# Reordering ScalarE copies, residual adds and the expert-count matmuls in the cross-attention stage of a decoder layer

### Which function is being tuned?

```python
x = x + self_attention(layernorm(x))                 # 16 heads of 8, 4 key/value heads
x = x + cross_attention(ctx, layernorm(x), ctx)      # 16 heads of 64, causal
x = x + moe(layernorm(x))
# cross_attention
q, k, v = queries @ Wq, keys @ Wk, values @ Wv
scores = where(tril, q @ k.T / sqrt(64), -1e30)
out = softmax(scores) @ v @ Wo
# moe
gate_probs = softmax(x @ Wg + bg)
_, top_idx = top_k(gate_probs, 2)
selected = gate_probs * expert_mask                  # normalised to sum 1
out = sum over experts of selected * (gelu(x @ W1 + b1) @ W2 + b2)
```

### What does the change do?

On ScalarE, in slot 0, the cast of the transposed input (`xT_hi`) and the exponential of the routing (`expd`) go ahead of the copy of the q fill; the exponential formerly stood behind the copy of the v fill. In slot 2 the copy of `r_xT` goes ahead of the copy of the k fill. On VectorE the residual adds move from slots 2 and 0 to the ends of slots 1 and 3. On TensorE the two matmuls that count tokens by expert go to `ps_m` and stand behind the probability transposes of slot 1; the wait on `placing` that stood ahead of the last probability transpose of slot 2 goes to later users of `ps_m`.

```diff
--- before.py
+++ after.py
@@ -715,21 +715,26 @@
                     wait(act, S["pv_product"], n - 3)
                     nc.scalar.copy(pT[:, u % 2, :, :].rearrange("p a n -> p (a n)"), ps_pt[:, :]).then_inc(S["p_copied"], 1)
 
+                if u == 0 and live(s + 2, STEPS):
+                    wait(act, S["transposed"], s + 3)
+                    nc.scalar.copy(xT_hi[:, par, :], ps_m[:, 0:TOK]).then_inc(S["xT_hi"], 1)
+                if u == 0 and live(s - 3, STEPS):
+
+                    wait(act, R["shifted"], s - 2)
+                    nc.scalar.activation(expd[:, :, :].rearrange("p t e -> p (t e)"),
+                                         shifted[:, :, :].rearrange("p t e -> p (t e)"), ACT.Exp).then_inc(R["exp"], 1)
                 if live(s + 1, STEPS):
                     wait(act, S["fill"], f + 1)
                     nc.scalar.copy(q_all[:, 1 - par, 2 * u:2 * u + 2, :].rearrange("p j n -> p (j n)"), ps_p[u % 2][:, :])\
                       .then_inc(S["filled"], 1)
-                if u == 0 and live(s + 2, STEPS):
-                    wait(act, S["transposed"], s + 3)
-                    nc.scalar.copy(xT_hi[:, par, :], ps_m[:, 0:TOK]).then_inc(S["xT_hi"], 1)
+                if u == 2 and live(s - 2, STEPS):
+
+                    wait(act, R["transposed"], s - 1)
+                    nc.scalar.copy(r_xT[:, :], ps_m[:, 0:TOK]).then_inc(R["xT_copied"], 1)
                 if live(s + 1, STEPS):
                     wait(act, S["fill"], f + 2)
                     nc.scalar.copy(k_all[:, 1 - par, 2 * u:2 * u + 2, :].rearrange("p j n -> p (j n)"),
                                    ps_p[(u + 1) % 2][:, :]).then_inc(S["filled"], 1)
-                if u == 2 and live(s - 2, STEPS):
-
-                    wait(act, R["transposed"], s - 1)
-                    nc.scalar.copy(r_xT[:, :], ps_m[:, 0:TOK]).then_inc(R["xT_copied"], 1)
                 if live(n, 4 * STEPS):
                     wait(act, S["lowered"], n + 1)
                     wait(act, S["normalised"], n - 1)
@@ -741,11 +746,6 @@
                     wait(act, S["pv_product"], 4 * s + 2 * (u // 2) - 2)
                     nc.scalar.copy(v_all[:, 1 - par, u // 2, 512 * (u % 2):512 * (u % 2) + 512], ps_p[u % 2][:, :])\
                       .then_inc(S["filled"], 1)
-                if u == 0 and live(s - 3, STEPS):
-
-                    wait(act, R["shifted"], s - 2)
-                    nc.scalar.activation(expd[:, :, :].rearrange("p t e -> p (t e)"),
-                                         shifted[:, :, :].rearrange("p t e -> p (t e)"), ACT.Exp).then_inc(R["exp"], 1)
                 if u == 3 and live(s - 2, STEPS):
 
                     if live(s - 4, STEPS):
@@ -771,6 +771,8 @@
 
             def slot(s, par, u):
                 n = 4 * s + u
+                if u == 0 and live(s - 2, STEPS):
+                    wait(dve, S["residual"], TPS * (s - 1))
                 def normalise():
                     if live(n - 1, 4 * STEPS):
                         old = (u - 1) % 2
@@ -797,19 +799,12 @@
                 if u % 2:
                     maximum()
                 normalise()
-                tile = {2: TPS * (s - 1), 0: TPS * (s - 2) + 1}.get(u)
-                if tile is not None and live(tile, TILES):
-                    wait(dve, S["out_product"], tile + 1)
-                    row = tile_of_x(tile)
-                    nc.vector.tensor_tensor(row, ps_m[:, 0:P], row, ALU.add).then_inc(S["residual"], 1)
                 if u == 2 and live(s + 3, STEPS):
                     for t in range(TPS):
                         ins = nc.vector.bn_stats(stats[:, 1 - par, t, :], tile_of_x(TPS * (s + 3) + t))
                     ins.then_inc(S["stats"], 1)
                 if u == 2 and live(s + 3, STEPS):
                     dve.wait_ge(S["stats"], s + 4)
-                if u == 0 and live(s - 2, STEPS):
-                    wait(dve, S["residual"], TPS * (s - 1))
                 if u % 2 == 0:
                     maximum()
                 if u == 1 and live(s - 2, STEPS):
@@ -849,7 +844,7 @@
                     r, q = s - 3, 1 - par
 
                     wait(dve, R["counted"], r + 1)
-                    nums = ps_st[0][:, 0:2 * TPS * E].rearrange("p (w t e) -> p w t e", w=2, t=TPS)
+                    nums = ps_m[:, 0:2 * TPS * E].rearrange("p (w t e) -> p w t e", w=2, t=TPS)
                     for t in range(TPS):
                         chain("placing", 6, r, t, tt(filled[:, t + 1, :], filled[:, t, :], nums[:, 1, t, :], ALU.add))
                     chain("placing", 6, r, 2, tt(place[:, :, :], filled[:, 0:TPS, :], nums[:, 0, :, :], ALU.add))
@@ -897,6 +892,12 @@
                                                       mean_var[:, 1 - par, t, 0:1], rstd[:, 1 - par, t:t + 1],
                                                       ALU.subtract, ALU.mult)
                     ins.then_inc(S["xn"], 1)
+                tile = {1: TPS * (s - 1), 3: TPS * (s - 1) + 1}.get(u)
+                if tile is not None and live(tile, TILES):
+                    wait(dve, S["out_product"], tile + 1)
+                    row = tile_of_x(tile)
+                    nc.vector.tensor_tensor(row, ps_m[:, 0:P], row, ALU.add).then_inc(S["residual"], 1)
+
             def body(s, par):
                 for u in range(4):
                     slot(s, par, u)
@@ -971,11 +972,18 @@
                     for a in range(4):
                         if a == 3 and r == 0 and live(n, 4 * STEPS):
                             wait(pe, S["lowered"], n)
-                            if u == 2:
-                                wait(pe, R["placing"], 6 * (s - 3) + 3)
                         ins = nc.tensor.transpose(ps_pt[:, a * P:(a + 1) * P],
                                                   probs[:, r, 2 * a:2 * a + 2, :].rearrange("p b k -> p (b k)"), ident[:, :])
                     ins.then_inc(S["p_transposed"], 1)
+                if u == 1 and live(s - 3, STEPS):
+
+                    wait(pe, R["mask"], s - 2)
+                    wait(pe, S["xT_lo"], cap(s + 3, STEPS))
+                    wait(pe, S["residual"], cap(TPS * (s - 1), TILES))
+                    by_expert = taken[:, :, :].rearrange("p t e -> p (t e)")
+                    nc.tensor.matmul(ps_m[:, 0:TPS * E], tri[:, :], by_expert, start=True, stop=True)
+                    nc.tensor.matmul(ps_m[:, TPS * E:2 * TPS * E], ones[:, :], by_expert, start=True, stop=True)\
+                      .then_inc(R["counted"], 1)
                 if live(n - 3, 4 * STEPS):
 
                     owner, tile, old = ((1 - par, 0), (1 - par, 1), (1 - par, 1), (par, 0))[u] + (1 - r,)
@@ -1007,14 +1015,6 @@
                         ins = nc.tensor.matmul(ps_st[h0][:, :], ident_r[:, :], later_keys[:, :, :].rearrange("p a k -> p (a k)"),
                                                start=False, stop=True, skip_group_check=True)
                     ins.then_inc(S["scores"], 1)
-                if u == 1 and live(s - 3, STEPS):
-
-                    wait(pe, R["mask"], s - 2)
-                    wait(pe, S["lowered"], cap(n, 4 * STEPS))
-                    by_expert = taken[:, :, :].rearrange("p t e -> p (t e)")
-                    nc.tensor.matmul(ps_st[0][:, 0:TPS * E], tri[:, :], by_expert, start=True, stop=True)
-                    nc.tensor.matmul(ps_st[0][:, TPS * E:2 * TPS * E], ones[:, :], by_expert, start=True, stop=True)\
-                      .then_inc(R["counted"], 1)
                 if live(s + 1, STEPS):
                     q_or_k_fill(s, par, u, 0)
                 if u == 0 and live(s + 2, STEPS):
@@ -1029,6 +1029,7 @@
 
                     wait(pe, R["xn"], s - 1)
                     wait(pe, S["residual"], cap(TPS * (s - 1) + 1, TILES))
+                    wait(pe, R["placing"], cap(6 * (s - 3) + 3, 6 * STEPS))
                     for tile in range(TPS):
                         ins = nc.tensor.transpose(ps_m[:, tile * P:(tile + 1) * P], r_xn[:, par, tile, :], ident[:, :])
                     ins.then_inc(R["transposed"], 1)
@@ -1041,6 +1042,7 @@
                         wait(pe, R["sorted"], 2 * (s - 2) + 1)
                     else:
                         wait(pe, S["xT_lo"], cap(s + 3, STEPS))
+                        wait(pe, R["placing"], 6 * (s - 3) + 3)
                     for c in range(8):
                         ins = nc.tensor.matmul(ps_m[:, 0:P], oT[:, t, c // 2, c % 2, :, :].rearrange("p b q -> p (b q)"),
                                                wo[:, c, :], start=(c == 0), stop=(c == 7))
```

### What does the profiler show before the change?

One profiled execution on the slowest core, in us unless ns is written; L12 is line 12 of the kernel. 1 busy time (PEld: TensorE's weight loads), 2 busy tenths in 40 slices (PEclk: granted clock), 3 DMA queues, 4 the chain that ended last, 5 costly groups with the idle time before them and its releaser, 6 DMA issues. The chain is left out here.

```text
span 810.0 us, 25063 instructions
## 1 busy us (share of the span) xinstructions
PE 666.4 (82%) x8867; PEld 588.9 (73%) x8867; DVE 573.5 (71%) x1642; ACT 449.7 (56%) x990; POOL 261.6 (32%) x354
## 2 busy tenths in 40 slices
PE   3788888888649999999999999999661499999930
PEld 2666666667438888888888888888550499999930
DVE  4677877876555777888888888977744367777715
ACT  3465655655326766666666666666420377777720
POOL 3122122122021112333333333332224057777640
PEclk9799999999859999999999999999985599999975
DMA  8101001001124000000000000000004122222109
GB/s 269 36 15 28 20 19 26 19 19 27 29 68 206 9 9 16 21 18 20 20 20 20 20 20 20 13 14 15 16 14 86 47 72 75 72 73 70 53 8 311
DMA packets 45433, 39.11 MB, mean 48 GB/s; under 512 B 14768, under 2 KB 41009, under 8 KB 45120
## 3 DMA queue, kind: packets, MB, share of 16 engines
q1 hardware_dynamic: 34704, 26.86, 11.6%
q0 software_dynamic: 4544, 8.47, 3.4%
q10 hardware_dynamic: 6128, 3.02, 1.4%
HBM read 24.48 MB, written 14.76 MB: 48 GB/s over the span
## 5 line engine op out<-in xcount | busy, mean ns | idle before, releaser
L1132 POOL DMA_INDIRECT results_by_token<-ex_y,ex_dest x78 | 79.8, 1023 | 25.3 <-issue 22.9
L1243 PE MATMUL ex_o<-ex_w_now,ex_hT 128*128 128x128 f32 x624 | 75.7, 275 | 0.0
L791 DVE TENSOR_REDUCE ca_neg_max<-ca_st 128x8 f32<-128x512 f32 x64 | 43.3, 677 | 44.3 <-PE ca_st L1007 26.1
L1243 PEld LDWEIGHTS ex_o<-ex_w_now,ex_hT 128*128 128x128 f32 x624 | 72.9, 192 | 0.0
L676 POOL DMA_INDIRECT rows_by_expert<-ro_rows,ro_place_u x64 | 63.6, 994 | 22.6 <-issue 22.3
L365 DVE TENSOR_REDUCE sa_z<-sa_ps_s 128x8 f32<-128x512 f32 x64 | 43.3, 676 | 38.9 <-PE sa_ps_s L463 37.9
L1045 PE MATMUL ca_m<-ca_wo,ca_oT 128*128 128x128 f32 x512 | 65.4, 283 | 2.3 <-DVE ro_logits L879 2.3
L1232 PE MATMUL ex_h<-ex_xT_hi,ex_w_now 128*128 128x256 f32 x312 | 63.2, 300 | 1.7 <-DVE ex_xT_lo L1204 1.7
L1156 ACT ACTIVATE ex_hT<-ex_h,ex_b_now 128x256 f32<-128x256 f32 x156 | 61.7, 473 | 5.0 <-PE ex_h L1232 4.5
L1045 PEld LDWEIGHTS ca_m<-ca_wo,ca_oT 128*128 128x128 f32 x512 | 62.4, 198 | 2.5 <-issue 2.5
L720 ACT COPY ca_q<-ca_p 128x512 f32<-128x512 f32 x64 | 37.6, 588 | 47.0 <-PE ca_p L946 46.9
(11 more groups left out here) (198 smaller groups left out, 2022.9 us busy)
## 6 DMA issues: line engine op xcount, KB each, us to landing
ex_rows<-rows_by_expert SPq DMA_DIRECT2D x39, 130.0 KB, 2.2
w<-in_ff_w SPq DMA_DIRECT2D x2, 2048.0 KB, 9.9
co_both<-results_by_token SPq DMA_DIRECT2D x8, 512.0 KB, 8.1
ca_keys<-in_ctxT SPq DMA_DIRECT2D x16, 128.0 KB, 2.1
out_x<-x_sb ACTq DMA_DIRECT2D x8, 256.0 KB, 6.2
results_by_token<-ex_y,ex_dest POOLq DMA_INDIRECT x78
sa_scratch_even<-sa_att SPq DMA_DIRECT2D x32, 32.0 KB, 1.6
sa_attT<-sa_scratch_even SPq DMA_DIRECT2D x8, 128.0 KB, 2.1
```

Of the source, the lines that this page charges most:

```text
L791: nc.vector.tensor_reduce(neg_max[:, u % 2, :], scores, axis=AX.X, op=ALU.max, negate=True)\
L1132: nc.gpsimd.indirect_dma_start(result_dram, at, y[:, q, h, :], None, bounds_check=TOPK * BATCH * SEQ - 1, oob_is_err=False)\
L1243: ins = nc.tensor.matmul(ps_o[q][:, h * P:(h + 1) * P], hT[:, q, c, h * P:(h + 1) * P], w2_now[:, (slot - 1) % SLOTS, c, :], start=(c == 0 ...
```

### What were the times without the change?

| | before |
|---|---|
| median of the runs, us | 807.64 |
| lowest and highest, us | 805.58, 811.86 |
| the profiled execution: time, span, us | 811.86, 810.0 |
| PE / DVE / ACT / POOL busy | 82% / 71% / 56% / 32% |

### What did the forecast say?

TensorE was taken to bound the stage; 1.35 us lost less 0.5 gained is 0.85 us a step, about 10 over 12 steps, less perhaps 1 in the drain: 807.6 + 9.5, about 817 us, 80% range 804 to 824.

### Did it help?

New time over old: 1.0586, so slower.

The changed kernel took 855.51 us (median of four runs, 855.02 to 857.21) against 808.02 us before in the same comparison: a ratio of 1.0586, 95% interval 1.0543 to 1.0632. It is 47.5 us slower, where about 9 us had been forecast. Executions more than 1.5% above the fastest of the same kernel are left out of every ratio.

What follows compares the result with a forecast made beforehand.

Steps and rivals of the forecast that it cites:

- The bound of the stage: Stage from 280 to 660 us: TensorE bounds it, with hardly any recurring wait except 6.6 us for the expert placing.
- The gain: TensorE, last probability transpose of slot 2: its wait for the expert placing goes, about 0.5 us a step.
- The stall of the v fill: TensorE, slot 0: v fill starts 1.35 us later, behind the q copy that now follows the routing exponential on ScalarE.
- The wait of the counts for `xT_lo`: TensorE, early slot 1: counts need `xT_lo`, about 1 us alone, but hidden behind the later v fill.
- The residual adds: VectorE: at most 0.8 us ahead of a stretch that idles 2.14 us for scores, so no cost.
- the last steps: Drain steps at the end of the stage: perhaps 1 us given back.

### Why was the prediction wrong?

**The bound of the stage: right.** The prediction said that TensorE bounds the stage, and its sum let every stall of TensorE lengthen the step in full. Before, TensorE was busy 215.0 of the 220 us from 340 to 560 us.

**The gain: right, and its price left out. This is the step that failed.** The prediction said that moving the counts out of the score bank "takes that wait away", about 0.5 us a step. The wait did go. But the counts were put into a bank (`ps_m`) that the output product of slot 1 also writes, and the change moves the wait for their reader to there. The reader is the placing, the additions on VectorE that turn the counts into places. The prediction checked the new wait ahead of the counts and never the new wait behind them, so its sum has this wait at nothing. Before the change the product started at 489.39 us in the step looked at, and the reader on VectorE was done at 492.75 us: both times were there to be read, and they are 3.4 us apart.

```profile
489.39 1.95 PE L1045 MATMUL ca_m<-ca_wo,ca_oT 128*128 128x128 f32 x16
```

```profile
492.58 0.17 DVE L855 TENSOR_TENSOR ro_place<-ro_filled,ca_st 128x16 f32<-128x16 f32 x1
```

Even the 1.35 us that TensorE was expected to be late would have left 2 us of wait a step. In the changed kernel TensorE waits 30.1 us in 14 steps for the placing ahead of the output product, about 2.0 us in most. **This wait is the main cause of the outcome.** With the counts and their waits put back, and the rest of the change kept, the kernel took 812.8 us against 807.2 before and 855.5 with the whole change. With this one wait added to the old kernel and nothing else, it was 6.9% slower.

**The stall of the v fill: right in kind, 1.0 us instead of 1.35.** The prediction said that the q copy, behind the exponential, would hold the v fill of slot 0. In the changed kernel the fill waits 1.04 us in the step looked at. Counted from the start of the slot's maximum, the fill started after 2.55 us, where 2.70 had been forecast, as the q copy began 0.12 us after the exponential had begun and not behind its end; and TensorE was ready for it after 1.51 us instead of the 1.35 of before. With the counts put back, the waits of TensorE grew by 6.5 us, where 10 were forecast, and the kernel was 5.6 us slower. So the time moved the way that was forecast, but the stall that stood for it carries 5.6 of the 47.5 us. Inside the full change even this does not add: with the order of ScalarE restored and the counts left in the shared bank, the kernel took 862.0 us and was no faster. The placing ends a chain of work on VectorE that starts with the scores of slot 0 and took 8.15 us in the step looked at of the kernel before and 8.4 us in that of the changed kernel; a TensorE that is earlier only waits longer for it. The product started 8.45 us after the start of that chain both with the new order of ScalarE and with the old one.

**The wait of the counts for `xT_lo` (the low part of the transposed input, written by VectorE): right that it is hidden behind the stall.** In the step looked at of the changed kernel the counts start at 362.30 us without a wait, and `xT_lo` ended at 362.13. It came into the open only with the order of ScalarE restored.

**The residual adds: right, they cost nothing.** Moved alone they gave a ratio of 1.0003, though VectorE waited 21.9 us at them.

**What the sum missed besides: the clock and the last steps.** In twelve steps of the changed kernel TensorE waited 24.0 us at the output product and 11.3 us at the v fill, where it had waited 5.7 us for the placing before: 29.6 us more. It was also busy 5.7 us longer with the same work, because after some of these waits its granted clock fell; it was 0.57 and 0.58 over the 4 us that followed one of them. A step with such a fall took about 26 us instead of 24.5, and three of the twelve were of that kind. Waits and clock make 35.3 of the 35.5 us by which the twelve steps grew. The prediction had no term for the clock. It also gave the last steps 1 us back without a reason; they took 9.1 us more, with 9.4 us of waits for the placing in them instead of 0.9. The Trainium skill, in "TensorE: Matmul & The Clock Gate", Part 1, says that this gate has two states only, 1.2 and 2.4 GHz; the stretches at 0.50 and 1.00 agree, and those at 0.57 and 0.58 hold a part of each.

The Trainium skill, in "PSUM — Partial Sum Buffer", section on bank collisions, says that TensorE must not write a bank while VectorE reads in it in the same group of 32 partitions, whatever the addresses, and that semaphores should guard by bank and such a group, or simply by bank. By that rule other columns of the shared bank would not have made the wait superfluous. No run here shows it.

### What carries over to other kernels?

When a tile moves to another bank, write down for that bank who writes it next, at which place in that engine's order, and when the last reader of the tile is through; the wait that vanishes from the old bank can reappear at the new one. Its size is the reader's end minus the next writer's start, both in the trace of before. Here the reader stood 8 us down a chain on VectorE, and the next writer came 3.4 us before its end. The price can be higher than the size, as a recurring wait can bring the clock down too. And look for such a wait before repairing a stall ahead of it in the engine's order: here the repair of that stall gave nothing while the wait stood.

### What did the runs show of the hardware?

The same wait does not always cost the same. With the wait added alone, TensorE waited 3.45 us and was then granted 0.50 of its clock, so that sixteen matmuls took 3.78 us; one step later it waited 3.37 us, was granted 1.00, and they took 2.05 us. In the changed kernel two idles of the same 2.03 us ended the same two ways: the product behind them took 2.67 us at 442 us and 2.05 us at 492 us. What decides between the two was not found out. A change can therefore cost clock without adding waits: with the order of ScalarE restored in the changed kernel, the waits of TensorE hardly differed, but the clock fell in six of twelve steps instead of three, and the kernel was 6.5 us slower.

The total did not repeat as well as usual either. With the wait alone four executions spread over 20 us, where thirteen of the kernel before spread over 3 us and four others over 6 us. They rank by their mean granted clock: 859.7 us at 0.921, 865.2 at 0.910, 876.2 at 0.894 and 880.1 at 0.888.
